# Memory attention on one core: straight code for the middle quads, both sets of transposes ahead of the odd update, memory adds couple by couple

## Chip, cores and metric

One Trainium2 chip; the program runs on 1 core. The metric is the device time of one execution in microseconds (us); the granted TensorE clock stands in the profile as a share of full speed (1.00 is 2.4 GHz, 0.50 is 1.2 GHz).

## The reference

Two transformer layers over x of 2048 x 256 in fp32, each an attention and a feed-forward block with layer norms. The change touches only the first block, the memory attention, with 16 heads of 128 and segments of 64 rows that are scanned in order:

```python
def step(carry, seg):
    mem, z = carry
    qq, kk, vv = seg
    sigma_q = jax.nn.elu(qq) + 1.0
    scores = jnp.einsum('bhsk,bhtk->bhst', qq, kk) / scale
    scores = jnp.where(causal_mask, scores, -jnp.inf)
    att_dot = jax.nn.softmax(scores, axis=-1) @ vv
    att_mem = sigma_q @ mem / (sigma_q @ z)
    sigma_k = jax.nn.elu(kk) + 1.0
    delta = vv - sigma_k @ mem / (sigma_k @ z)
    mem_new = mem + jnp.einsum('bhsk,bhsv->bhkv', sigma_k, delta)
    z_new = z + sigma_k.sum(axis=-2, keepdims=True).transpose(0, 1, 3, 2)
    att = beta * att_mem + (1.0 - beta) * att_dot
    out = att.reshape(Bsz, SEG, H * DV) @ Wo
    return ((mem_new, z_new), out)
```

Each segment reads the memory that the segment before it has updated.

## The kernel before

`build` runs five phases one after the other: input norm, memory attention, the first feed-forward block with the next projection, the second attention, the last block. Each phase is a block with one instruction stream per engine; the streams are tied together by semaphores.

`phase_memory_attention` works on groups of 4 heads (`G`), that is two couples of two heads (`COUPLES`), in four groups (`GROUPS`). A pair is two neighbouring segments of 64 rows, the even and the odd one, of a group; a group has 16 pairs, in four quads of four (slots 0 to 3). So there are 64 pairs. `pairs` (L428) writes out the order for every engine but SP: the quads 1 and 2 of a group are a hardware loop of two rounds (`Fori`, L435), quads 0 and 3 are written out.

The stream of TensorE for one pair (`pair`, L696): `retrieve` (L629) of the even segment reads the memory with the queries and the keys; `attend` of the pair before; `next_unit(0)`, a third of the projection for the next half (12 matmuls of 256 columns; `unit`); the even `update` (L646), which multiplies sigma_k with the negated delta into `update_ps`; `turn_att` (L658) turns the attention of the pair before in `turn_ps`; `next_unit(1)`; `retrieve` of the odd segment; in slot 0 also `project_out` of the quad before (48 matmuls into `y_ps`); `next_unit(2)`, the values; two transposes of `probs` into `turn_ps` (L722); the odd `update`; four transposes of sigma_k of the next pair into the same `turn_ps` (`turn_sigma`, L618); and the scores of the next pair (`score`, L604). The matmuls have four tile forms, which the profile shows by rows and columns: 128*128 for projections and transposes, 64*128 for updates, 128*64 for reads and scores, 64*64 for `attend`.

`scores_ps` and `y_ps` are the halves of one PSUM bank. So in slot 0 the scores wait until ACT has copied `y_ps` (`copy_y`, L788). ACT's order at the end of a pair: copy of the turned probs (`probs_t`, L828), `read_memory` (L769, four copies into `from_memory`), in slot 0 `copy_y`, then the copies of the values.

DVE subtracts the update from the memory (`update`, L891): for the even segment in one instruction (L896, 516 elements), for the odd one in two, by halves (L900, 258 elements each), with one signal (`memory_ready`) behind the second. The next pair's even `retrieve` waits for that signal and for `from_memory_ready`.

Of the kernel before, what the change touches and what calls it, by code (L numbers as in the profile page):

```python
# [314 lines left out]
def phase_memory_attention(nc, core, y_out, sigmoids, first_weights, w_q, w_k, w_v, w_o, betas, side_mask):  # L315
# [5 lines left out]
    with ExitStack() as ctx:  # L321
# [26 lines left out]
        sigma_k = m.sb("sigma_k", [P, 2, COUPLES, DH])  # L348
# [8 lines left out]
        scores_ps, y_ps = scores_y_ps[:, 0, :], scores_y_ps[:, 1, :]  # L357
        rows_ps = m.ps("rows_ps", [P, 2, 512])
# [26 lines left out]
        updated, memory_ready = Beat(m, "updated", 2), Beat(m, "memory_ready", 2)  # L385
# [42 lines left out]
        def pairs(eng, pair):  # L428

            def body(g, i, kind):  # L430
                for b in range(2):
                    for p in range(2):
                        pair(Pair(g, i, b, p, kind))
            def middle(g):
                with eng.Fori(1, QUADS - 1) as i:  # L435
                    body(g, i, "middle")
            body(0, 0, "first")
            for g in range(GROUPS - 1):
                middle(g)
                body(g, QUADS - 1, "switch")  # L440
                body(g + 1, 0, "middle")
            middle(GROUPS - 1)
            body(GROUPS - 1, QUADS - 1, "last")
# [121 lines left out]
        def _(pe):  # L565
# [38 lines left out]
            def score(n, h, b, p, y_before=None):  # L604
                if p == 0:
                    raw_copied.wait(pe, h)
                if y_before is not None:
                    y_copied.wait(pe, y_before)
                masked.wait_before(pe, n)
                for i in range(COUPLES):  # L610
                    for seg in (EVEN, ODD):
                        for a in range(2):
                            at = (2 * i + BLOCK[seg][a]) * SEG
                            mm = pe.matmul(scores_ps[HALF_ROWS[a], at:at + SEG], q_t[b][:, i, a, p, seg, :], k_t[b][:, i, a, p, seg, :],
                                           start=True, stop=True)
                mm.then_inc(scored.sem, 1)

            def turn_sigma(n, h, b, p):  # L618

                if p == 0:  # L620
                    sigma_ready.wait(pe, h)
                probs_t_ready.wait_before(pe, n)
                for seg in (EVEN, ODD):
                    for i in range(COUPLES):
                        keys = sigma_kt[b][:, i, p, 2 * seg:2 * seg + 2, :].rearrange("p a c -> p (a c)")
                        mm = pe.transpose(turn_ps[:, seg * COUPLES + i, :], keys, core.ident[:])
                mm.then_inc(sigma_turned.sem, 1)

            def retrieve(x, seg):  # L629
                if seg == EVEN:  # L630
                    memory_ready.wait_before(pe, x.n)
                    from_memory_ready.wait_before(pe, x.n)
                else:
                    memory_ready.wait(pe, x.n, 1)
                for i in range(COUPLES):
                    for a in range(2):
                        pe.matmul(read_of(query_read(BLOCK[seg][a], i))[HALF_ROWS[a], :], sigma_q[x.b][:, i, a, x.p, seg, :],  # L637
                                  memory[:, a, i, :], start=True, stop=True)
                for i in range(COUPLES):
# [6 lines left out]
            def update(n, seg):  # L646
# [4 lines left out]
                for i in range(COUPLES):  # L651
                    for half, rows in enumerate(HALF_ROWS):
                        last = pe.matmul(update_ps[:, half, i, :], sigma_k[rows, seg, i, :], neg_delta[rows, i, :], start=True, stop=True)  # L653
# [42 lines left out]
            def pair(x):  # L696
# [14 lines left out]
                update(x.n, EVEN)  # L711
# [8 lines left out]
                att_lo_ready.wait_before(pe, x.n)  # L720
                for i in range(COUPLES):
                    mm = pe.transpose(turn_ps[:, i, :], probs[:, i, :, :].rearrange("p b c -> p (b c)"), core.ident[:])  # L722
                mm.then_inc(probs_turned.sem, 1)
                update(x.n, ODD)
                if x.has_next_pair:
                    turn_sigma(x.n + 1, x.next_h, x.next_b, 1 - x.p)
                    score(x.n + 1, x.next_h, x.next_b, 1 - x.p, x.q - 1 if x.slot == 0 and not x.first else None)
# [9 lines left out]
        def _(act):  # L737
# [65 lines left out]
            def pair(x):  # L803
# [5 lines left out]
                act.activation(sigma_k[:].rearrange("p s i d -> p (s i d)"), turn_ps[:].rearrange("p a b -> p (a b)"),  # L809
# [15 lines left out]
                if x.before_switch:  # L825
                    split_weights(x.g + 1, 1)
                probs_turned.wait(act, x.n)
                act.activation(probs_t[:].rearrange("p i b c -> p (i b c)"), turn_ps[:, 0:COUPLES, :].rearrange("p a b -> p (a b)"),  # L828
                               ACT.Copy).then_inc(probs_t_ready.sem, 1)
                read_memory(x.n)  # L830
                if x.slot == 0 and not x.first:
                    copy_y(x.q - 1)
                next_unit(2)
# [8 lines left out]
        def _(dve):  # L842
# [48 lines left out]
            def update(x, seg):  # L891
                updated.wait(dve, x.n, seg + 1)
                if seg == ODD and x.group_ends:
                    reset_memory().then_inc(memory_ready.sem, 1)
                elif seg == EVEN:
                    dve.tensor_tensor(memory[:], memory[:], update_ps, ALU.subtract).then_inc(memory_ready.sem, 1)  # L896
                else:
                    for half in range(2):
                        a = HOME[seg][half]
                        last = dve.tensor_tensor(memory[:, a], memory[:, a], update_ps[:, half], ALU.subtract)  # L900
                    last.then_inc(memory_ready.sem, 1)
# [1303 lines left out]
```

## Time and profile before

| what | value |
|---|---|
| median of 3 runs | 1791.42 us (1780.54 to 1792.1) |
| profiled execution: device time | 1794.3 us |
| its span, first to last instruction | 1792.6 us |
| mean granted clock of TensorE | 0.931 |
| TensorE busy | 1586.3 us, 88% of the span |
| ACT busy | 1075.5 us, 60% |
| DVE busy | 1014.5 us, 57% |
| POOL busy | 522.3 us, 29% |

Busy times are sums over all phases. A row of the timeline has the start in us from the beginning of the span, the duration, the engine, the line of the kernel, the operation, output and inputs with the tile form, and how many like instructions are taken together; in brackets the idle time of the engine before it and what ended it. PE is TensorE's matmul, PEld its weight load, PEldq the queue that issues it. Matmuls overlap, so the distance between two starts is the time that a group takes.

### The profile page before, as it was taken

The numbers are of one execution on the slowest core, as the hardware profiler recorded it, in microseconds if no ns is written. First come the engines' busy times: TensorE is split into PE (matmuls) and PEld (weight loads), VectorE is DVE, ScalarE is ACT, GpSimd is POOL, SyncE is SP. The second block draws the span as 40 slices with busy tenths as digits, with TensorE's granted clock in tenths as the row PEclk, the third lists the DMA queues.
The fourth block names the chain that finished last, engine by engine and source line by source line (L and its number), as shares of the span: only waits on it lengthen the run. The fifth ranks groups of instructions, "written<-read, shape, count | busy, mean of one in ns | idle before, by whom it ended". The sixth has DMA issues, their size and how long they took to land. (4 is left out here: it accounts for less than half of the span.)

```text
span 1792.6 us, 40238 instructions
## 1 busy us (share of the span) xinstructions
PE 1586.3 (88%) x14992; PEld 1183.4 (66%) x14992; DVE 1014.5 (57%) x2173; ACT 1075.5 (60%) x2636; POOL 522.3 (29%) x947
## 2 busy tenths in 40 slices
PE   2899999999999999998499977888899999959886
PEld 2788888888888888886377764343333333238775
DVE  5555566556555555564354535677788887024442
ACT  2766777767766776674443331267777878634332
POOL 2233233333232333331542210132234111034332
PEclk9899999999999999999699986599999999559998
DMA  6100001000100000000502427012200000000000
GB/s 224 45 5 4 4 10 40 5 3 10 43 5 3 4 13 5 1 3 4 171 1 95 147 88 256 8 32 60 61 20 2 1 2 2 1 10 1 13 13 24
DMA packets 47484, 64.47 MB, mean 36 GB/s; under 512 B 6208, under 2 KB 29152, under 8 KB 46816
## 3 DMA queue, kind: packets, MB, share of 16 engines
q1 hardware_dynamic: 39648, 51.20, 8.5%
q10 hardware_dynamic: 7680, 11.14, 2.0%
q8 instruction: 104, 1.70, 0.4%
q14 instruction: 52, 0.43, 0.1%
HBM read 41.08 MB, written 20.99 MB: 35 GB/s over the span
## 5 line engine op out<-in xcount | busy, mean ns | idle before, releaser
L1894 ACT ACTIVATE att_probs<-att_keyed_ps 128x512 f32<-128x512 f32 (+3 forms) x640 | 306.7, 532 | 143.0 <-PE att_keyed_ps L1802 129.4
L1903 DVE TENSOR_REDUCE att_maxima<-att_rows_ps 128x2 f32<-128x1024 f32 (+3 forms) x320 | 334.4, 1063 | 77.2 <-PE att_rows_ps L1787 41.3
L1821 PE MATMUL att_out_ps<-att_probs,values_v_ones 128*32 128x256 f32 (+1 forms) x2304 | 194.6, 413 | 4.7 <-ACT att_out_t L1877 4.3
L534 POOL TENSOR_TENSOR mem_v_rest<-mem_v,mem_beta_rest 128x512 f32<-128x512 f32 x64 | 82.1, 1284 | 303.7 <-DVE mem_probs L917 286.0
L559 POOL TENSOR_TENSOR mem_weighted_memory<-mem_from_memory,mem_beta 128x512 f32<-128x512 f32 x64 | 81.8, 1277 | 235.2 <-ACT mem_from_memory L776 235.2
L900 DVE TENSOR_TENSOR mem_memory<-mem_memory,mem_rows_ps 128x258 f32<-128x258 f32 x120 | 45.4, 420 | 144.5 <-PE mem_rows_ps L653 144.5
L828 ACT ACTIVATE mem_probs_t<-mem_turn_ps 128x256 f32<-128x256 f32 x64 | 24.5, 383 | 156.9 <-PE mem_turn_ps L722 156.9
L1821 PEld LDWEIGHTS att_out_ps<-att_probs,values_v_ones 128*32 128x32 f32 x2304 | 48.1, 113 | 82.1 <-ACT att_probs L1894 46.7
L896 DVE TENSOR_TENSOR mem_memory<-mem_memory,mem_rows_ps 128x516 f32<-128x516 f32 x64 | 44.3, 692 | 92.5 <-PE mem_rows_ps L653 92.5
L653 PE MATMUL mem_rows_ps<-mem_neg_delta,mem_sigma_k 64*128 64x129 f32 x1024 | 91.6, 297 | 3.2 <-DVE mem_att L924 1.9
L591 PE MATMUL mem_proj_ps<-mem_v_hi,mem_keyed_hi 128*128 128x256 f32 x256 | 77.7, 303 | 10.9 <-DVE mem_sigma L869 7.5
L816 ACT ACTIVATE mem_probs<-mem_probs,mem_neg_max 128x64 f32<-128x64 f32 x256 | 86.0, 337 | 2.1
L637 PE MATMUL mem_read_ps<-mem_memory,mem_sigma 128*64 128x129 f32 x1024 | 84.2, 284 | 2.6 <-issue 2.1
L600 PE MATMUL mem_proj_ps<-core_xt_hi,mem_k_hi 128*128 128x256 f32 (+1 forms) x256 | 80.0, 312 | 7.4 <-DVE mem_v_lo L849 7.4
L1700 POOL TENSOR_SCALAR_AFFINE_SELECT att_probs<-att_probs 128x256 f32<-128x256 f32 x128 | 51.0, 406 | 119.5 <-ACT att_probs L1894 119.1
L767 ACT ACTIVATE mem_exp_min<-mem_exp_min 128x512 f32<-128x512 f32 x128 | 81.0, 633 | 4.0
L653 PEld LDWEIGHTS mem_rows_ps<-mem_neg_delta,mem_sigma_k 64*128 64x128 f32 x1024 | 67.3, 186 | 24.3 <-issue 19.1
L882 DVE SCALAR_TENSOR_TENSOR mem_neg_delta<-mem_read_ps,mem_inv_den,mem_v 128x128 f32<-128x128 f32 x256 | 78.2, 347 | 4.9 <-DVE mem_inv_den L877 0.3
L642 PE MATMUL mem_read_ps<-mem_memory,mem_sigma 128*64 128x129 f32 x1024 | 79.0, 273 | 0.0
L1271 DVE SCALAR_TENSOR_TENSOR back_hidden<-back_up_ps,back_up_scales,back_silu 128x512 f32<-128x512 f32 x32 | 24.0, 749 | 96.0 <-ACT back_silu L1253 96.0
L600 PE MATMUL mem_proj_ps<-core_xt_hi,mem_q_hi 128*128 128x256 f32 (+1 forms) x256 | 77.4, 303 | 0.0
L765 ACT ACTIVATE mem_exp_min<-mem_proj_ps 128x512 f32<-128x512 f32 x128 | 75.7, 592 | 0.0
(294 smaller groups left out, 4694.5 us busy)
## 6 DMA issues: line engine op xcount, KB each, us to landing
q_parts<-front_parts SPq DMA_DIRECT2D x24, 256.0 KB
stacks_k_rest<-k_parts SPq DMA_DIRECT2D x24, 256.0 KB, 9.1
k_parts<-front_parts SPq DMA_DIRECT2D x18, 256.0 KB
stacks_q_odd<-q_parts ACTq DMA_DIRECT2D x16, 256.0 KB, 5.1
in_x<-L_attn_x SPq DMA_DIRECT2D x4, 512.0 KB, 5.6
raw_k<-L_attn_Wk SPq DMA_DIRECT2D x4, 512.0 KB, 4.7
raw_q<-L_attn_Wq SPq DMA_DIRECT2D x4, 512.0 KB, 5.5
raw_v<-L_attn_Wv SPq DMA_DIRECT2D x4, 512.0 KB, 6.7
```

The source lines that it names most:

```text
L534: pool.tensor_tensor(v_rest[b][:, p], v[b][:, p], beta_rest[:], ALU.mult).then_inc(v_rest_ready.sem, 1)
L559: pool.tensor_tensor(weighted_memory[:], from_memory[:], beta[:].unsqueeze(1).to_broadcast([P, 2, COUPLES, DH]), ALU.mult).then_inc(memory ...
L600: last = pe.matmul(bank[:, a * HALF:(a + 1) * HALF], w[:, k, head], x(k), start=(k == 0 and i == 0), stop=(k == KD - 1 and i == 2))
L637: pe.matmul(read_of(query_read(BLOCK[seg][a], i))[HALF_ROWS[a], :], sigma_q[x.b][:, i, a, x.p, seg, :], memory[:, a, i, :], start=True, st ...
L642: last = pe.matmul(read_of(key_read(i))[HALF_ROWS[rows], :], sigma_kt[x.b][:, i, x.p, PLACE[a][seg], :], memory[:, a, i, :], start=True, s ...
L653: last = pe.matmul(update_ps[:, half, i, :], sigma_k[rows, seg, i, :], neg_delta[rows, i, :], start=True, stop=True)
L767: act.activation(exp_min[:, s % 2, :], exp_min[:, s % 2, :], ACT.Exp, scale=-1.0).then_inc(exped.sem, 1)
L816: e = act.activation(flat[:, at, :], flat[:, at, :], ACT.Exp, bias=neg_max[:, at:at + 1], scale=DH ** -0.5, accum_out=row_sum[:, at:at + 1])
L882: last = dve.scalar_tensor_tensor(out=neg_delta[:, i, 0:DH], in0=read_of(key_read(i))[:, 0:DH], scalar=inv_den[:, 0, i:i + 1], in1=v[x.b][ ...
L1821: last = pe.matmul(out_ps[2 * HD * i:2 * HD * (i + 1), low:high], v_ones.weights(kb, side * PAIRS1 + 2 * g + hp), probs[:, s % 3, hp, side ...
L1894: act.activation(probs[:, s % 3, i // SIDES, i % SIDES, off:CHUNK], keyed_ps[:, (G * s + i) % 3, off:CHUNK], ACT.Exp, scale=HD ** -0.5).th ...
L1903: dve.reduce_max(maxima[:, :, hp, r, kc], rows_ps[:, place_of["rows", 2 * t + hp] % 2, :, 0:width], AX_X).then_inc(rows_read, 1)
```

## The change

1. `pairs` writes out quads 1 and 2 of each group; no hardware loop is left in the streams of TensorE, ACT, DVE and POOL (SP keeps its own).
2. The probs transposes go to `y_ps` (as `probs_turn_ps`), not to `turn_ps`. The sigma transposes follow directly behind them, and the odd `update` comes after both. `sigma_k` has two buffers, by slot.
3. The waits follow: sigma transposes wait for the keys' part of `sigma_ready` and for `att_lo_ready`; scores wait for `probs_t_ready`; in slot 0 the probs transposes wait for `y_copied`, and no longer the scores. ACT copies y before it waits for the turned probs.
4. DVE's odd update goes by couples (each 2 x 129 elements, both halves of one couple) with a signal for each. The even `retrieve` takes queries and keys couple by couple and waits for each couple's signal.

```diff
-        sigma_k = m.sb("sigma_k", [P, 2, COUPLES, DH])
+        sigma_k = [m.sb(f"sigma_k{b}", [P, 2, COUPLES, DH]) for b in range(2)]
...
+        probs_turn_ps = y_ps.rearrange("p (i c) -> p i c", c=P)
...
-        updated, memory_ready = Beat(m, "updated", 2), Beat(m, "memory_ready", 2)
+        updated, memory_ready = Beat(m, "updated", 2), Beat(m, "memory_ready", 1 + COUPLES)
...
             def middle(g):
-                with eng.Fori(1, QUADS - 1) as i:
+                for i in range(1, QUADS - 1):
                     body(g, i, "middle")
...
-            def score(n, h, b, p, y_before=None):
+            def score(n, h, b, p):
                 if p == 0:
                     raw_copied.wait(pe, h)
-                if y_before is not None:
-                    y_copied.wait(pe, y_before)
+                probs_t_ready.wait_before(pe, n)
                 masked.wait_before(pe, n)
...
-                if p == 0:
-                    sigma_ready.wait(pe, h)
-                probs_t_ready.wait_before(pe, n)
+                sigma_ready.wait(pe, h, 2 * p + 1)
+                att_lo_ready.wait_before(pe, n, 2)
...
                 if seg == EVEN:
-                    memory_ready.wait_before(pe, x.n)
                     from_memory_ready.wait_before(pe, x.n)
                 else:
                     memory_ready.wait(pe, x.n, 1)
                 for i in range(COUPLES):
+                    if seg == EVEN:
+                        memory_ready.wait_before(pe, x.n, COUPLES - i)
                     for a in range(2):
                         pe.matmul(read_of(query_read(BLOCK[seg][a], i))[HALF_ROWS[a], :], sigma_q[x.b][:, i, a, x.p, seg, :],
                                   memory[:, a, i, :], start=True, stop=True)
-                for i in range(COUPLES):
                     for rows in range(2):
...
                 probs_ready.wait(pe, x.n)
-                att_lo_ready.wait_before(pe, x.n)
+                if x.slot == 0 and not x.first:
+                    y_copied.wait(pe, x.q - 1)
                 for i in range(COUPLES):
-                    mm = pe.transpose(turn_ps[:, i, :], probs[:, i, :, :].rearrange("p b c -> p (b c)"), core.ident[:])
+                    mm = pe.transpose(probs_turn_ps[:, i, :], probs[:, i, :, :].rearrange("p b c -> p (b c)"), core.ident[:])
                 mm.then_inc(probs_turned.sem, 1)
-                update(x.n, ODD)
                 if x.has_next_pair:
                     turn_sigma(x.n + 1, x.next_h, x.next_b, 1 - x.p)
-                    score(x.n + 1, x.next_h, x.next_b, 1 - x.p, x.q - 1 if x.slot == 0 and not x.first else None)
+                update(x.n, ODD, x.slot)
+                if x.has_next_pair:
+                    score(x.n + 1, x.next_h, x.next_b, 1 - x.p)
...
-                probs_turned.wait(act, x.n)
-                act.activation(probs_t[:].rearrange("p i b c -> p (i b c)"), turn_ps[:, 0:COUPLES, :].rearrange("p a b -> p (a b)"),
-                               ACT.Copy).then_inc(probs_t_ready.sem, 1)
-                read_memory(x.n)
                 if x.slot == 0 and not x.first:
                     copy_y(x.q - 1)
+                probs_turned.wait(act, x.n)
+                act.activation(probs_t[:].rearrange("p i b c -> p (i b c)"), y_ps, ACT.Copy).then_inc(probs_t_ready.sem, 1)
+                read_memory(x.n)
...
                 if seg == ODD and x.group_ends:
-                    reset_memory().then_inc(memory_ready.sem, 1)
+                    reset_memory().then_inc(memory_ready.sem, COUPLES)
...
-                    for half in range(2):
-                        a = HOME[seg][half]
-                        last = dve.tensor_tensor(memory[:, a], memory[:, a], update_ps[:, half], ALU.subtract)
-                    last.then_inc(memory_ready.sem, 1)
+                    for i in range(COUPLES):
+                        dve.tensor_tensor(memory[:, :, i], memory[:, :, i], update_ps[:, 1::-1, i],
+                                          ALU.subtract).then_inc(memory_ready.sem, 1)
```

## Rows read from the trace of the kernel before

**Rows 1.** Busy time by stretch: length, engines' busy time, granted clock, DMA.

```profile
301.45:400.70 99.25, 97.27 (x1106) 85.35 (x1106) 55.54 (x152) 69.21 (x203) 31.66 (x65) 1.00 0.01 4
```

**Rows 2.** Timeline of TensorE, end of a plain straight pair into the next.

```profile
398.60 0.38 PE L722 MATMUL mem_turn_ps<-core_ident,mem_probs 128*128 128x128 f32 x2
398.91 0.72 PE L653 MATMUL mem_rows_ps<-mem_neg_delta,mem_sigma_k 64*128 64x129 f32 x8
399.56 0.66 PE L626 MATMUL mem_turn_ps<-core_ident,mem_sigma 128*128 128x128 f32 x4
400.14 0.69 PE L614 MATMUL mem_scores_y_ps<-mem_k_t,mem_q_t 128*64 128x64 f32 x16
400.69 0.66 PE L637 MATMUL mem_read_ps<-mem_memory,mem_sigma 128*64 128x129 f32 x8
401.15 0.64 PE L642 MATMUL mem_read_ps<-mem_memory,mem_sigma 128*64 128x129 f32 x8
...
404.58 0.66 PE L662 MATMUL mem_turn_ps<-core_ident,mem_att 128*128 128x128 f32 x4
404.99 0.36 PE L600 MATMUL mem_proj_ps<-core_xt_hi,mem_q_hi 128*128 128x256 f32 x1
```

**Rows 3.** Timeline of ACT and DVE beside it.

```profile
399.30 1.14 ACT L776 ACTIVATE mem_from_memory<-mem_read_ps,mem_inv_den 128x128 f32<-128x128 f32 x4
...
399.68 0.76 DVE L900 TENSOR_TENSOR mem_memory<-mem_memory,mem_rows_ps 128x258 f32<-128x258 f32 x2 [1.05 <-PE mem_rows_ps L653]
```

**Rows 4.** Timeline of TensorE: even reads that begin stretches, one with its scores.

```profile
104.40 0.44 PE L637 MATMUL mem_read_ps<-mem_memory,mem_sigma 128*64 128x129 f32 x4
...
203.07 0.44 PE L637 MATMUL mem_read_ps<-mem_memory,mem_sigma 128*64 128x129 f32 x4
...
252.99 0.39 PE L637 MATMUL mem_read_ps<-mem_memory,mem_sigma 128*64 128x129 f32 x4
...
300.74 0.69 PE L614 MATMUL mem_scores_y_ps<-mem_k_t,mem_q_t 128*64 128x64 f32 x16
301.45 0.33 PE L637 MATMUL mem_read_ps<-mem_memory,mem_sigma 128*64 128x129 f32 x2
```

**Rows 5.** Instructions of line 600: count, ns min/median/max, first and last start.

```profile
L600 PEldq FUSED_REGOPS  x768: 64/74/83, 105.6 to 790.2; - x192
```

**Rows 6.** Waits of TensorE: us in total, times, longest.

```profile
PE mem_scores_y_ps L614 <- ACT mem_y_stage L791: 8.9, 15, 0.6
```

**Rows 7.** Timeline of TensorE and ACT, end of a slot 0 pair.

```profile
413.33 0.28 PE L591 MATMUL mem_proj_ps<-mem_v_hi,mem_keyed_hi 128*128 128x256 f32 x1
...
414.76 0.38 PE L722 MATMUL mem_turn_ps<-core_ident,mem_probs 128*128 128x128 f32 x2
...
415.18 0.38 ACT L828 ACTIVATE mem_probs_t<-mem_turn_ps 128x256 f32<-128x256 f32 x1 [6.74 <-PE mem_turn_ps L722]
...
416.46 0.41 ACT L791 ACTIVATE mem_y_stage<-mem_scores_y_ps 128x256 f32<-128x256 f32 x1
...
416.93 0.45 PE L614 MATMUL mem_scores_y_ps<-mem_k_t,mem_q_t 128*64 128x64 f32 x8 [0.55 <-ACT mem_y_stage L791]
```

**Rows 8.** Group of line 900: count, busy us, mean ns, idle before.

```profile
L900 DVE TENSOR_TENSOR mem_memory<-mem_memory,mem_rows_ps 128x258 f32<-128x258 f32 x120 | 45.4, 420 | 144.5 <-PE mem_rows_ps L653 144.5
```

**Rows 9.** Timeline of DVE and TensorE at three hand-overs.

```profile
427.34 0.75 DVE L900 TENSOR_TENSOR mem_memory<-mem_memory,mem_rows_ps 128x258 f32<-128x258 f32 x2
428.35 0.52 PE L637 MATMUL mem_read_ps<-mem_memory,mem_sigma 128*64 128x129 f32 x5 [0.18 <-issue]
...
826.24 0.69 DVE L896 TENSOR_TENSOR mem_memory<-mem_memory,mem_rows_ps 128x516 f32<-128x516 f32 x1 [0.85 <-PE mem_rows_ps L653]
826.98 0.66 PE L637 MATMUL mem_read_ps<-mem_memory,mem_sigma 128*64 128x129 f32 x8 [0.20 <-DVE mem_memory L896]
...
827.45 0.69 DVE L929 TENSOR_TENSOR mem_att_lo<-mem_turn_ps,mem_att_hi 128x512 fp32r<-128x512 f32 x1
828.29 0.41 PE L722 MATMUL mem_turn_ps<-core_ident,mem_probs 128*128 128x128 f32 x2 [0.20 <-DVE mem_att_lo L929]
```

More of the change, by code:

```diff
@@ L644, in retrieve, with update @@
                 last.then_inc(retrieved.sem, 1)
-            def update(n, seg):
+            def update(n, seg, slot):
                 if seg == EVEN:
@@ L652, in update @@
                     for half, rows in enumerate(HALF_ROWS):
-                        last = pe.matmul(update_ps[:, half, i, :], sigma_k[rows, seg, i, :], neg_delta[rows, i, :], start=True, stop=True)
+                        last = pe.matmul(update_ps[:, half, i, :], sigma_k[slot % 2][rows, seg, i, :], neg_delta[rows, i, :], start=True, stop=True)
                 last.then_inc(updated.sem, 1)
@@ L710, in pair @@
                 next_unit(0)
-                update(x.n, EVEN)
+                update(x.n, EVEN, x.slot)
                 if not x.first:
@@ L808, in pair @@
                 sigma_turned.wait(act, x.n)
-                act.activation(sigma_k[:].rearrange("p s i d -> p (s i d)"), turn_ps[:].rearrange("p a b -> p (a b)"),
+                act.activation(sigma_k[x.slot % 2][:].rearrange("p s i d -> p (s i d)"), turn_ps[:].rearrange("p a b -> p (a b)"),
                                ACT.Copy).then_inc(sigma_k_ready.sem, 1)
```

## The prediction

> **What bounds the kernel now.** I read the page's engine totals and its 40 slices first (in which part of the span TensorE is full), then the busy time by stretch, then the timeline of a few pairs of the memory-attention phase, then the waits. In a stretch of eight pairs TensorE is busy 97.27 of 99.25 us at a granted clock of 1.00 (2.4 GHz), ACT 69.21, DVE 55.54, POOL 31.66 [rows 1]. So inside this phase TensorE's own sequence sets the pace: what is worth anything is a TensorE gap, a TensorE instruction, or a new wait of TensorE. A faster ACT or DVE is worth nothing in itself. The change touches this phase alone; the phases behind it start later or earlier by what this one gains.
>
> A plain pair at its end [rows 2], counted from the start of the two probs transposes (398.60): odd update at 0.31, sigma transposes at 0.96, scores at 1.54, next pair's even reads at 2.09. Beside it, the memory add on DVE runs from 1.08 to 1.84 and ACT's from_memory ends at 1.84 [rows 3]: both are done 0.25 before the reads, so they are just hidden by the transposes and the scores that lie between.
>
> **The change, part by part.**
>
> *The loop over middle quads becomes straight code.* In the loops TensorE's queue works 768 register operations of 74 ns, 24 in each of the 32 looped pairs [rows 5]. The price is read by stretch. A straight quad runs from 252.99 to 301.45, 48.46 us, of which its last pair loses 0.16 on the way into the loop (scores to reads 0.71 instead of 0.55) [rows 2, 4]. Eight straight pairs are thus 2 x 48.30 = 96.60. Looped, eight pairs take 203.07 - 104.40 = 98.67 in the first group and 400.69 - 301.45 = 99.24 in the second [rows 2, 4]; the four groups lie between these, mean 98.95. 4 x 2.35 + 4 x 0.16 = 10.0 us saved. Half of all pairs already run as straight code at the lower price, so I expect no new cost from more of it; the bounds are 0 and 4 x 2.64 + 0.64 = 11.2. ACT, DVE and POOL lose their loops too: hidden, they have room.
>
> *The wait for the copy of y.* Once per quad the scores of the next pair wait for ACT's copy of y (0.55 us idle at 416.93): 8.9 us in 15 waits [rows 6, 7]. The change has ACT copy y before it waits for the probs transposes, and TensorE wait for it ahead of these. Before them ACT had been idle 6.74 us [rows 7], and y is complete when the unit of 12 matmuls behind it starts (413.33); the transposes begin at 414.76, so the 0.41 us copy fits into 1.43 us [rows 7]. Behind the moved wait on TensorE stand the transposes and all that follow, but nothing is late. All 8.9 us are saved; if the cover were gone, the wait would come back at its old size. The copy's place behind from_memory is empty afterwards, which helps the v copies that follow.
>
> *Transposes side by side.* Six transposes of one tile form now follow each other. Four that are followed by work of the same form take 0.41 (404.58 to 404.99), 0.103 each; two that are followed by the 64-row update take 0.31, so the change of form costs 0.105; four followed by the scores take 0.58, which makes it 0.17 there [rows 2]. After: 6 x 0.103 + 0.105 puts the update at 0.72, its 0.65 puts the scores at 1.37, their 0.55 puts TensorE at the reads at 1.92, 0.17 earlier than now. That alone would be 10.5 us in 63 pairs.
>
> *But the memory add moves along with the update.* DVE starts 0.77 after the update's first matmul (398.91 to 399.68) [rows 2, 3], so now at 1.49. One add of 258 elements takes 420 ns [rows 8] and two take 0.76 together [rows 3], so couple 0 is complete at 1.91, couple 1 at 2.25. The reads of couple 0 need 1.91 plus the hand-over from DVE to TensorE. Three rows show a hand-over [rows 9]: 0.05 with TensorE empty (add ends 826.93, reads 826.98), 0.15 where TensorE waited only shortly (828.14 to 828.29), 0.26 straight behind scores (428.09 to 428.35). I take 0.15, the middle one, since the block here is short: reads at 2.06, 0.03 earlier than now. The ends are 1.96 (0.13 gained) and 2.17 (0.08 lost). Over 63 pairs: 1.9 us gained, between +8.2 and -5.0. Couple 1 comes at 2.25 + 0.15 = 2.40, and the first half of the reads (400.69 to 401.15, [rows 2]) lasts 0.46, to 2.52: covered. from_memory at 1.84 + 0.15 is earlier than couple 0. So the freed mode change is mostly handed back as a wait for couple 0.
>
> *The signal of each add.* No row of before shows two adds that both signal. Bounds: nothing, or the second add starts only when the first has ended, 2.33 instead of 2.25, still covered; I take nothing. Two adds in 0.76 where one takes 0.42 means that the second starts 0.34 after the first, while the first still runs [rows 3, 8]; that is what covers couple 1.
> The Trainium skill speaks against this (VectorE: DVE Perf Modes, The DRAIN you can't avoid): the next DVE operation begins only after a drain of about the operation's duration less 266 ns. By that, as an estimate, the second add would start 0.57 after the first, couple 1 would come 0.11 too late, and 63 pairs would lose 6.9 us. The trace of before shows otherwise by its 0.76, and decides. The same section says that a semaphore after each operation adds nothing to a semaphore after the last; no run here shows that yet.
>
> *The other waits.* Scores now wait for ACT's copy of the turned probs: it starts 0.42 behind the transposes and lasts 0.38 [rows 7], so 0.80 against scores at 1.37. Sigma transposes wait only for the keys' half; the queries' half is still waited for ahead of the reads. Two buffers of sigma_k cost nothing. Two or three more wait instructions per pair sit in TensorE's queue while it works; I put them at nothing; at most, by the smallest hand-over of 0.05 [rows 9], three would cost 0.15 per pair, 9.5 us, which is inside the range below. The regrouped reads have the same instructions.
>
> **Sum.** 10.0 + 8.9 + 1.9 = 20.8 us. The profiled execution took 1794.3 us (span 1792.6), so 1773.5; the median of the runs is 1791.42, 2.9 below it, so on that scale 1770.6. I say 1771.
>
> **Rivals**, on the scale of the median.
> 1. The hand-over is 0.05: reads at 1.96, 8.2 instead of 1.9: 1764. For: the same reads behind a DVE add at 826.98. Against: there TensorE had run empty.
> 2. The hand-over is 0.26: 5.0 lost instead of 1.9 gained: 1777.5, within 1%. For: 428.35 is the same wait straight behind scores. Against: it is one place of three alike, and DVE was late for another reason there.
> 3. Straight code brings nothing (what the register operations cost comes back as waiting for instructions): 10.0 less, 1780.6, within 1%. Against: the straight quad at 252.99.
> 4. Slower: the adds by couple, which step through PSUM backwards and through memory with gaps, take as long as the add of all 516 elements, 0.69 [rows 9]. Couple 0 would be complete at 2.18, handed over at 2.44; couple 1 at 2.79 + 0.26 = 3.05, 0.11 after the first half of the reads (taken as 0.50). 0.46 lost in each of 63 pairs is 29.0 us against the 18.9 of loop and copy: 1794.3 - 18.9 + 29.0 - 2.9 = 1801.5. It turns slower than before from about 0.61 us for one add. Against: the adds of 258 and 516 elements differ as their sizes do [rows 8, 9], and the wider one already reads PSUM across two banks.
>
> **How the numbers follow.** Forecast (hand-over 0.10 to 0.20, thus 1768 to 1774) 0.50; rival 1 0.18; rival 2 0.18; rival 3 0.10; rival 4 0.04. A change of 1% (17.9 us, below 1773.5) is about what a measurement of this kernel can tell from none. Faster by more: 0.45 of the forecast's 0.50 and rival 1, 0.63. Within 1%: the rest of it and rivals 2 and 3, 0.33. Slower: 0.04. The range 1760 to 1782 takes in rivals 1 to 3 with the few us by which runs differ.
>
> **What would show it.** Right: no register operations on TensorE's queue, eight pairs of any group in some 96 us; no wait of scores on the copy of y; one transposes stretch of 0.72 ahead of the update; a short wait of the even reads on DVE's add, about 0.1 us; two adds still 0.76 apart from start to end. Wrong: even reads that start later than 2.2 behind the first transposes, a stretch of straight code with idle that nothing explains, or adds that last over 0.5 us each.

## The result, and the profile after

The changed kernel took 1784.42 us, median of 23 runs (1764.7 to 1825.92); the kernel before, beside it, 1796.47 (23 runs, 1780.06 to 1843.88). Over the executions that lie within 1.5% of the fastest of their kernel, the ratio is 0.992, with an interval of 0.9894 to 0.9946: some 0.8% faster, less than 1%, where 1771 was forecast (before at 1791.42). The gain in the memory attention is there, but smaller than the sum said; part of it is then hidden by TensorE's granted clock in later phases, which differs from one execution to the next, in both kernels. The profiled execution of the changed kernel took 1825.92 us at a mean clock of 0.894, so only its memory attention, at 1.00, is read from it; the late phases are read from profiles of the same kernel at 0.915 and 0.918.

How long the memory attention lasts is read here, for every kernel, from one row: the instructions of line 637, one of the two read lines of `retrieve`, with the start of the first and of the last of them. Before, then after (count, ns min/median/max, first and last start):

```profile
L637 PE MATMUL mem_read_ps<-mem_memory,mem_sigma x1024: 271/274/325, 63.1 to 835.4; 128*64 128x129 f32 x171
```

```profile
L637 PE MATMUL mem_read_ps<-mem_memory,mem_sigma x1024: 271/273/325, 62.3 to 817.8; 128*64 128x129 f32 x171
```

835.4 - 63.1 = 772.3 has become 755.5, 16.8 us less; forecast were 20.8. (The expectations below count from the first even reads to the last, which comes to 4.6 or 4.7 us less: 767.7 before, 750.8 after.) Eight pairs of the second group, quads 1 and 2, as in [rows 1], are now (length, busy us of PE, PEld, DVE, ACT and POOL with counts, granted clock, DMA share, GB/s):

```profile
296.79:392.42 95.63, 95.56 (x1105) 85.10 (x1105) 54.58 (x153) 69.32 (x203) 31.89 (x65) 1.00 0.02 5
```

3.6 us less than [rows 1], and the "some 96" that the prediction named. The register operations of [rows 5] are gone from the trace. TensorE shows 95.56 of 95.63 us busy and thus hardly any idle; that it waits in here all the same is seen only from starts. A plain pair's end, which answers to [rows 2] and [rows 3]:

```profile
321.41 0.38 PE L722 MATMUL mem_scores_y_ps<-core_ident,mem_probs 128*128 128x128 f32 x2
...
321.63 0.60 PE L625 MATMUL mem_turn_ps<-core_ident,mem_sigma 128*128 128x128 f32 x4
321.83 0.38 ACT L831 ACTIVATE mem_probs_t<-mem_scores_y_ps 128x256 f32<-128x256 f32 x1 [1.13 <-PE mem_scores_y_ps L722]
322.11 1.14 ACT L777 ACTIVATE mem_from_memory<-mem_read_ps,mem_inv_den 128x128 f32<-128x128 f32 x4
322.16 0.72 PE L652 MATMUL mem_rows_ps<-mem_neg_delta,mem_sigma_k 64*128 64x129 f32 x8
322.80 0.69 PE L614 MATMUL mem_scores_y_ps<-mem_k_t,mem_q_t 128*64 128x64 f32 x16
322.92 0.76 DVE L899 TENSOR_TENSOR mem_memory<-mem_memory,mem_rows_ps 128x258 f32<-128x258 f32 x2 [1.50 <-PE mem_rows_ps L652]
...
323.50 0.44 PE L637 MATMUL mem_read_ps<-mem_memory,mem_sigma 128*64 128x129 f32 x4
```

From the first probs transpose: sigma transposes at 0.22, odd update at 0.75, scores at 1.39, reads at 2.09. So the transposes did move together (update at 0.75; 0.72 was worked out), but the reads begin at 2.09 exactly as before [rows 2]. From scores to reads it is 0.70 where it was 0.55. from_memory ends at 1.84, 0.25 ahead of the reads; couple 0's add starts at 1.51 and, at 0.42 for one [rows 8], ends at 1.93, 0.16 ahead. Which of the two holds the reads can't be told from this row: that is what the experiments are for.

The end of a slot 0 pair, which answers to [rows 7]:

```profile
309.62 0.39 ACT L792 ACTIVATE mem_y_stage<-mem_scores_y_ps 128x256 f32<-128x256 f32 x1 [5.09 <-PE mem_scores_y_ps L670]
...
310.86 0.38 PE L722 MATMUL mem_scores_y_ps<-core_ident,mem_probs 128*128 128x128 f32 x2
```

The copy of y is over 0.85 us before the transposes, and the wait of [rows 6] no longer stands among the waits. One wait of TensorE in this phase grew, for the low part of the value weights where a group gives way to the next. Before, then after (us in total, times, longest):

```profile
PE mem_proj_ps L591 <- DVE mem_v_lo L849: 3.4, 3, 1.1
```

```profile
PE mem_proj_ps L592 <- DVE mem_v_lo L849: 4.7, 3, 1.6
```

### The profile page after: what moved, and what is told of

Same layout as the page of the kernel before. It is cut to its first block and busy times, and to the rows that moved or that the text cites. A ratio compares the mean times of both kernels' runs of the same rounds, so it can differ in the third digit from the quotient of the medians.

```text
span 1824.2 us, 37774 instructions
## 1 busy us (share of the span) xinstructions
PE 1633.6 (90%) x14992; PEld 1201.6 (66%) x14992; DVE 1012.1 (55%) x2173; ACT 1075.7 (59%) x2636; POOL 521.3 (29%) x947
## 5 line engine op out<-in xcount | busy, mean ns | idle before, releaser
L1820 PE MATMUL att_out_ps<-att_probs,values_v_ones 128*32 128x256 f32 (+1 forms) x2304 | 219.0, 460 | 2.3 <-ACT att_out_t L1876 2.3
L637 PE MATMUL mem_read_ps<-mem_memory,mem_sigma 128*64 128x129 f32 x1024 | 108.3, 284 | 2.1 <-DVE mem_memory L889 0.7
L641 PE MATMUL mem_read_ps<-mem_memory,mem_sigma 128*64 128x129 f32 x1024 | 103.5, 273 | 0.0
L601 PE MATMUL mem_proj_ps<-core_xt_hi,mem_k_hi 128*128 128x256 f32 x256 | 79.2, 309 | 7.4 <-DVE mem_v_lo L849 7.4
L601 PE MATMUL mem_proj_ps<-core_xt_hi,mem_q_hi 128*128 128x256 f32 x256 | 77.6, 303 | 0.0
L670 PE MATMUL mem_scores_y_ps<-mem_o_hi,mem_att_hi 128*128 128x256 f32 x256 | 74.5, 291 | 1.4 <-DVE mem_att_lo L928 1.4
```

Source lines behind the costliest of these rows:

```text
L601: last = pe.matmul(bank[:, a * HALF:(a + 1) * HALF], w[:, k, head], x(k), start=(k == 0 and i == 0), stop=(k == KD - 1 and i == 2))
L641: last = pe.matmul(read_of(key_read(i))[HALF_ROWS[rows], :], sigma_kt[x.b][:, i, x.p, PLACE[a][seg], :], memory[:, a, i, :], start=True, s ...
L1820: last = pe.matmul(out_ps[2 * HD * i:2 * HD * (i + 1), low:high], v_ones.weights(kb, side * PAIRS1 + 2 * g + hp), probs[:, s % 3, hp, side ...
```

## The experiments

**Each part by itself.** Four kernels: the changed one again; before with the loops written out; before with the copy of y moved; before with both of these, that is the change without its side-by-side order and adds by couple.

```diff
straight:
-                with eng.Fori(1, QUADS - 1) as i:
+                for i in range(1, QUADS - 1):
copy_early:
+                if x.slot == 0 and not x.first:
+                    copy_y(x.q - 1)
                 probs_turned.wait(act, x.n)
...
                 read_memory(x.n)
-                if x.slot == 0 and not x.first:
-                    copy_y(x.q - 1)
```

> The changed kernel once more, for a profile of a run at the usual granted clock. The memory-attention stretch (first to last even reads, 767.7 us before, 750.8 after) does not hang on the run: 750.8 within 0.5. If the rest of the program is untouched by the change, the device time is 16 to 18 us under the kernel before in runs of like clock; if the later phases lose something by it, the span outside the stretch is longer than before by 2 us or more at the same mean clock.

> The kernel before with the middle quads written out, nothing else. By the prediction's term: the stretch of 767.7 us gets 10.0 shorter, to 757.7, no register operations are left on TensorE's queue, and plain pairs take 10.5 us everywhere. By the rival (straight code costs what the loop did): it stays above 765.

> The kernel before with ACT's copy of y moved ahead of its wait for the turned probs, nothing else. By the prediction's term: the 15 waits of the scores go, 8.9 us, the stretch takes 758.8. If something else is late behind them (the memory add or from_memory hold the next reads), only 8 us or less go.

> Both of these, the transposes and the adds as before. If the transposes side by side and the adds by couple bring nothing (my theory now: the mode change that they save comes back as a wait of the even reads), the stretch is as long as the changed kernel's, 750 to 751, and the device times of the two are the same. If they bring the 1.9 us of the prediction, this one takes 752 to 753; if they lose, it is under 750.

The line-637 rows of straight, copy_early and straight_copy, in this order:

```profile
L637 PE MATMUL mem_read_ps<-mem_memory,mem_sigma x1024: 271/274/324, 62.7 to 825.2; 128*64 128x129 f32 x171
```

```profile
L637 PE MATMUL mem_read_ps<-mem_memory,mem_sigma x1024: 271/274/324, 62.4 to 824.6; 128*64 128x129 f32 x171
```

```profile
L637 PE MATMUL mem_read_ps<-mem_memory,mem_sigma x1024: 271/274/324, 63.4 to 817.6; 128*64 128x129 f32 x171
```

Against before's 772.3: loops out 762.5 (9.8 less, forecast 10.0), copy moved 762.2 (10.1 less, forecast 8.9), both 754.2 (18.1 less, forecast 18.9). The changed kernel took 755.5 again. So two of the three terms hold almost to the microsecond, and the third, transposes side by side with adds by couple, turns from a gain of 1.9 into a loss of 1.3. That is the size by which the wait for the value weights grew: straight_copy shows 3.4 us of it, as before, the changed kernel 4.7. The plain pairs take 10.55 us from transposes to transposes in both.

By their times this could not be seen: the changed kernel again took 1796.66 (ratio 1.0009, 0.9977 to 1.004), straight_copy 1779.63 (0.9911, 0.9862 to 0.9961), straight 1799.38 and copy_early 1795.23 in one run each, with before at 1794.98. More on that below.

**What holds the even reads.** Four edits of the changed kernel: from_memory ahead of the copy of the turned probs; the odd adds cut to their last column; both (these two kernels leave out the rest of the odd update of the memory); and the odd adds by halves again, one signal for all.

```diff
from_memory_first:
+                read_memory(x.n)
                 probs_turned.wait(act, x.n)
...
-                read_memory(x.n)
short_adds:
-                        dve.tensor_tensor(memory[:, :, i], memory[:, :, i], update_ps[:, 1::-1, i],
+                        dve.tensor_tensor(memory[:, :, i, DH:], memory[:, :, i, DH:], update_ps[:, 1::-1, i, DH:],
halves:
-                    for i in range(COUPLES):
...
+                    for half in range(2):
+                        a = HOME[seg][half]
+                        last = dve.tensor_tensor(memory[:, a], memory[:, a], update_ps[:, half], ALU.subtract)
+                    last.then_inc(memory_ready.sem, COUPLES)
```

> The changed kernel, with ACT's four copies into from_memory ahead of its wait for the turned probs, so that they end before the update. Theory A (the even reads wait for from_memory): the reads, now 2.09 us behind the first transposes, come 0.03 earlier, as soon as couple 0 is there (first add ends 1.93, hand-over 0.12 to 0.15), and the stretch shortens by about 1 to 3 us from 750.8. Theory B (they wait for couple 0's add alone): reads stay at 2.09, the stretch at 750.8. If the probs come late to ACT by the new order, the scores move behind 1.40.

> The changed kernel with odd adds that take only the last of the 129 columns of each couple (the odd segment's update of the memory is left out but for the sum of keys), so that DVE's adds last under 0.2 us each and are over before the scores end. Theory A: the reads still wait for from_memory, 2.09 behind the transposes, 0.25 behind its end; the stretch stays at 750.8. Theory B: the reads come at 1.95, where TensorE has issued the scores, 0.14 less in 63 pairs, the stretch takes 742.

> from_memory first and the short adds together (the same part of the memory update is left out): neither is late. Both theories: reads at 1.95, the stretch about 742 us, as long as TensorE's own sequence takes. If the reads stay at 2.09 here too, neither wait holds them and the cost lies in TensorE's own change of tile form.

> The changed kernel with the odd adds by halves and one release behind the second, as in the kernel before. The second add ends 2.28 behind the first transposes; with a hand-over of 0.12 to 0.15 the reads come at 2.40 to 2.43 instead of 2.09, 0.31 to 0.34 later in 60 pairs: the stretch takes 769 to 771, longer than before the change by 2. This is what the adds by couple are worth. If the hand-over were 0.25 here, 2.53 and 777.

The same plain pair's end in each. from_memory_first:

```profile
283.49 1.14 ACT L777 ACTIVATE mem_from_memory<-mem_read_ps,mem_inv_den 128x128 f32<-128x128 f32 x4 [0.17 <-DVE mem_neg_delta L882]
...
284.02 0.38 PE L722 MATMUL mem_scores_y_ps<-core_ident,mem_probs 128*128 128x128 f32 x2
...
285.54 0.76 DVE L899 TENSOR_TENSOR mem_memory<-mem_memory,mem_rows_ps 128x258 f32<-128x258 f32 x2 [1.49 <-PE mem_rows_ps L652]
...
286.11 0.44 PE L637 MATMUL mem_read_ps<-mem_memory,mem_sigma 128*64 128x129 f32 x4
```

short_adds:

```profile
285.06 0.38 PE L722 MATMUL mem_scores_y_ps<-core_ident,mem_probs 128*128 128x128 f32 x2
...
285.76 1.14 ACT L777 ACTIVATE mem_from_memory<-mem_read_ps,mem_inv_den 128x128 f32<-128x128 f32 x4
...
286.57 0.23 DVE L899 TENSOR_TENSOR mem_memory<-mem_memory,mem_rows_ps 128x2 f32<-128x2 f32 x2 [1.50 <-PE mem_rows_ps L652]
...
287.15 0.44 PE L637 MATMUL mem_read_ps<-mem_memory,mem_sigma 128*64 128x129 f32 x4
```

both_away:

```profile
281.04 0.38 PE L722 MATMUL mem_scores_y_ps<-core_ident,mem_probs 128*128 128x128 f32 x2
...
282.43 0.69 PE L614 MATMUL mem_scores_y_ps<-mem_k_t,mem_q_t 128*64 128x64 f32 x16
282.55 0.23 DVE L899 TENSOR_TENSOR mem_memory<-mem_memory,mem_rows_ps 128x2 f32<-128x2 f32 x2 [1.49 <-PE mem_rows_ps L652]
...
282.95 0.39 PE L637 MATMUL mem_read_ps<-mem_memory,mem_sigma 128*64 128x129 f32 x4
```

halves:

```profile
278.60 0.38 PE L722 MATMUL mem_scores_y_ps<-core_ident,mem_probs 128*128 128x128 f32 x2
...
280.11 0.76 DVE L900 TENSOR_TENSOR mem_memory<-mem_memory,mem_rows_ps 128x258 f32<-128x258 f32 x2 [1.49 <-PE mem_rows_ps L652]
...
281.01 0.44 PE L637 MATMUL mem_read_ps<-mem_memory,mem_sigma 128*64 128x129 f32 x4 [0.34 <-DVE mem_memory L900]
```

With from_memory over long before (284.63), the reads still begin at 286.11 - 284.02 = 2.09, now 0.15 behind couple 0's add (285.54 + 0.42). With the adds over early (286.80), they still begin at 2.09, 0.25 behind from_memory (286.90). With both away, at 1.91: the 1.92 that the prediction had worked out for TensorE by itself. So two waits end at the same moment, 0.18 later than TensorE could go on, and taking either away is worth almost nothing. The phase lasts 755.0 in from_memory_first, 755.7 in short_adds and 742.3 in both_away, worked out as above (the last from 63.2 to 805.5): 13 us that neither gives alone. In from_memory_first one thing is gained and one lost: the wait for the value weights falls from 4.7 to 3.3, but in a pair next to a group's end (transposes at 223.90) from_memory itself is late, the probs' copy behind it too, and the scores begin at 2.06 instead of 1.39.

Why 0.25 behind from_memory and 0.15 behind the add? Not because of the engines. TensorE's queue has two wait instructions ahead of the even reads, and the change turned their order round: in before the wait for `memory_ready` stands first and the one for `from_memory_ready` second, in the changed kernel it is the other way (see the diff of `retrieve`). The two wait instructions of one pair in short_adds (reads at 287.15), in from_memory_first (286.11), and in before at the pair of [rows 9] (428.35) and at that of [rows 2] (400.69): count, duration in ns, start of the first and of the second:

```profile
L312 PEldq EVENT_SEMAPHORE  x2: 51/51/51, 286.9 to 287.0; - x2
L312 PEldq EVENT_SEMAPHORE  x2: 51/51/51, 285.4 to 286.0; - x2
L312 PEldq EVENT_SEMAPHORE  x2: 51/51/51, 428.1 to 428.2; - x2
L312 PEldq EVENT_SEMAPHORE  x2: 51/51/51, 400.5 to 400.6; - x2
```

The from_memory that belongs to [rows 9]:

```profile
426.68 1.14 ACT L776 ACTIVATE mem_from_memory<-mem_read_ps,mem_inv_den 128x128 f32<-128x128 f32 x4
```

In short_adds the first wait passes when from_memory ends (286.90), and the second follows only 0.1 later, although the adds had been over since 286.80. In from_memory_first the first had passed at 285.4, and only the second follows the add (285.96). In before at [rows 9] the add is late (428.09) and from_memory long over (427.82); there the add's wait stands first, the other must still be passed, and the add's hand-over is 0.26. So a producer whose wait stands first hands over in about 0.25, one whose wait stands second in about 0.15. DVE's add shows both, and ACT needs no 0.25 of its own: behind its copy of y the scores began after 0.06 [rows 7]. No run turns the order round and changes nothing else.

The times of from_memory_first, 1787.25 (ratio 0.99, 0.9835 to 0.9964), and of the single runs, 1793.81 for short_adds, 1772.18 for both_away and 1801.48 for halves, stand against 1796.4 for before.

halves shows what the adds by couple are for: reads at 2.41, 0.14 behind the second add, and a phase of 773.7 (62.6 to 836.3), 18.2 longer than the changed kernel's and 1.4 longer than before's. Side by side, without the couples, would have cost more than loops and copy bring.

**A shorter first add.** from_memory_first with four adds of 129 elements, a signal for each, and the reads behind each half's own signal.

```diff
                     for i in range(COUPLES):
-                        dve.tensor_tensor(memory[:, :, i], memory[:, :, i], update_ps[:, 1::-1, i],
-                                          ALU.subtract).then_inc(memory_ready.sem, 1)
+                        for a in range(2):
+                            dve.tensor_tensor(memory[:, a, i], memory[:, a, i], update_ps[:, 1 - a, i],
+                                              ALU.subtract).then_inc(memory_ready.sem, 1)
```

> from_memory_first with the odd memory update in four adds of 129 elements (couple by couple, half by half) and a signal for each; the even reads take each half behind its own signal. Theory 1 (with from_memory out of the way the first add and a hand-over of 0.16 set the reads; the first add is shorter by some 0.13): reads at about 1.96 behind the first probs transposes instead of 2.09, the memory attention 5 to 8 us shorter than in from_memory_first. Theory 2 (the four adds together end later than the two, and the last of them sets the pace): the first reads come earlier, but the reads last longer by as much, and the phase is not shorter by over 1 us. Theory 3 (something else than the add holds the reads at 2.09): reads at 2.09 as before.

The pair's end again, and the group of the adds (count, busy us, mean ns):

```profile
282.60 0.38 PE L722 MATMUL mem_scores_y_ps<-core_ident,mem_probs 128*128 128x128 f32 x2
...
284.12 0.88 DVE L900 TENSOR_TENSOR mem_memory<-mem_memory,mem_rows_ps 128x129 f32<-128x129 f32 x4 [1.50 <-PE mem_rows_ps L652]
...
284.56 0.43 PE L637 MATMUL mem_read_ps<-mem_memory,mem_sigma 128*64 128x129 f32 x3
```

```profile
L900 DVE TENSOR_TENSOR mem_memory<-mem_memory,mem_rows_ps 128x129 f32<-128x129 f32 x240 | 53.1, 284 | 169.5 <-PE mem_rows_ps L652 169.5
```

Reads at 1.96, as theory 1 had it: 0.16 behind the first add (284.12 + 0.284). So with from_memory away, it is the add of couple 0 that holds them. But the phase is only 3.4 us shorter than in from_memory_first (751.6, from 62.1 to 813.7), 0.05 in each of 63 pairs of the 0.13 by which the reads begin earlier. Most of the rest goes into reads that last longer, as theory 2 had it: in the plain pair the next matmuls come 1.13 behind the first reads (285.69), in from_memory_first 1.03 (287.14). The time was 1791.82 (ratio 0.9955, 0.9913 to 0.9998).

**The late phases and the clock.** The phase of the second attention takes 445.9 us in before's profile (from the first matmul into its keyed PSUM tile, 1139.3, to the first of the last block, 1585.2), but 464.4 in 'again' (1121.2 to 1585.6), which gives the 17 us back. In between, 304 us pass in each. Stretches of 25 us from the phase's start (columns as above; the granted clock is the third from the end), before, then 'once_more', the changed kernel a third time, whose phase took 467.5:

```profile
1139.30:1164.30 25.00, 23.95 (x155) 10.50 (x153) 16.29 (x19) 11.84 (x29) 6.30 (x16) 0.50 0.01 2
1164.30:1189.30 25.00, 21.90 (x250) 10.69 (x249) 19.50 (x25) 16.89 (x44) 10.93 (x36) 1.00 0.01 2
1189.30:1214.30 25.00, 22.08 (x247) 9.76 (x241) 19.54 (x24) 18.39 (x40) 6.96 (x26) 1.00 0.28 76
```

```profile
1123.50:1148.50 25.00, 23.95 (x155) 10.56 (x153) 16.35 (x19) 11.84 (x29) 6.28 (x16) 0.50 0.01 1
1148.50:1173.50 25.00, 23.49 (x187) 10.63 (x185) 15.28 (x20) 13.54 (x34) 9.35 (x33) 0.64 0.01 2
1173.50:1198.50 25.00, 24.28 (x169) 10.32 (x165) 14.25 (x17) 13.49 (x28) 3.23 (x13) 0.59 0.07 21
1198.50:1223.50 25.00, 22.31 (x242) 9.72 (x245) 19.43 (x25) 17.62 (x39) 6.89 (x23) 1.00 0.29 80
```

The first stretch is alike in both, 155 matmuls at 0.50 (1.2 GHz), with TensorE busy; then before gets 1.00 (2.4 GHz) and the changed kernel 0.64 and 0.59, in which it gets through 187 and 169 matmuls instead of 250 and 247, and 1.00 only in the fourth. (In 'again' the first three stood at 0.64, 0.50 and 0.59.) Does this hang on the moment at which the phase begins? The very last pair's probs transposes, issued 30, 60 or 90 times, move it:

```diff
pad_18 (30 and 60 pairs of transposes in pad_6 and pad_12):
-                for i in range(COUPLES):
+                for i in [k % COUPLES for k in range(COUPLES if x.has_next_pair else 180)]:
                     mm = pe.transpose(probs_turn_ps[:, i, :], probs[:, i, :, :].rearrange("p b c -> p (b c)"), core.ident[:])
```

> The changed kernel a third time, beside the three that follow. Its memory attention ended 17 us earlier than before's, but the second attention phase took 464.4 us in the run 'again' where before's took 445.9; TensorE's granted clock stood at 0.50 for about 75 us at the phase's start there, for 25 us in before. Theory A (what the phase costs hangs on the moment at which it begins, so it is fixed for one kernel on one chip): again about 464 us, and a time near 1796. Theory B (it varies from execution to execution by chance): 436 to 497 us, with runs of the same kernel spread alike.

> The changed kernel, with the two transposes of probs of the very last pair issued 30 times over, some 6 us of TensorE work that change no value and move all later phases by 6 us. Theory A (the moment at which the second attention begins decides on its clock): the phase starts near 1127 and takes another length than 464 us by more than 5 us, either way (the run 'straight', which began at 1128.2, took 462.1; 'copy_early', at 1132.4, took 452.2); the time is not that of the changed kernel plus 6. Theory B (chance, or the kernel's code): the same length within 5 us, the time 6 us longer.

> The same with 60 times, some 12 us. Theory A: the phase starts near 1133 and takes about 452 us, as in 'copy_early' (1132.4), so the time is that of the changed kernel or less, although 12 us of work were added. Theory B: 464 us, and 12 us longer.

> The same with 90 times, some 18 us: the second attention begins where before's does, near 1139. Theory A: it takes about 446 to 453 us, as in before (1139.3) and 'halves' (1140.0); the whole run takes as long as the changed kernel without the added work, within 3 us. Theory B: 464 us, and 18 us longer, 1814.

In pad_12 the phase begins at 1133.9 and took 461.7 us, not 452; in pad_18 it begins at 1141.2, 2 us from before's moment, and took 470.3, not 446 to 453 (pad_6 474.0, once_more 467.5; pad_6 and pad_18 were profiled at 0.911 and 0.914, below their middle clocks). pad_18's median lies 22 us above once_more's beside it, not within 3. Theory A falls. And Theory B is right only in part: the times (1791.7 once more, 1791.9, 1805.71 and 1813.65) hold executions at many clocks. Each execution has its mean granted clock listed, and that orders them: at 0.930 to 0.935, 37 executions of before average 1793.7 us, 10 of the changed kernel 1777.2; at 0.915 to 0.918, 10 of before 1814.2 and 11 of the changed one 1796.8. One slope fits all kernels, 12.6 us for each 0.01 of clock, with a scatter of 1.3 us over 176 executions at 0.905 or more (71 of before, and those in the table). Against before, at one and the same clock (with two standard errors):

| kernel | executions | against before, us |
|---|---|---|
| before, in the place of a tried kernel (see below) | 9 | +0.5 +- 0.9 |
| changed | 41 | -17.1 +- 0.5 |
| straight_copy | 10 | -18.7 +- 0.9 |
| from_memory_first | 4 | -18.3 +- 1.3 |
| quarters | 12 | -19.8 +- 0.8 |
| pad_6, pad_12, pad_18 | 10, 10, 9 | -10.5, -3.9, +3.9, each +- 0.9 |

These are the shares of the memory attention again, to within 1 us (16.8, 18.1, 17.3 and 20.7 by the line-637 rows), and added work counts in full. What remains is which clock an execution gets. In the middle it is 0.931 for before (80 executions) and 0.918 for the changed kernel (47); the means, 0.926 and 0.920, lie closer, and both kernels have executions from below 0.9 to above 0.94. To see whether that comes from the place of a tried kernel among the runs, before was run in that place:

> The kernel before in the place of a tried kernel, beside its own runs. If the lower granted clock of the changed kernel's executions comes from the place in the order of runs: the mean clock of these executions also lies near 0.92 in the middle, the median near 1805 to 1812. If it comes from the kernel: the middle clock is 0.931 and the median 1793 to 1796, as in the runs beside it.

> The changed kernel beside the two others. At equal granted clock 17 us below before: 1777 at 0.931, 1796 at 0.917. Its middle clock is 0.92 if the kernel makes the difference, and that of before_itself if the place does.

before_itself: 0.930 in the middle, 1797.91 us (ratio 1.0009, 0.997 to 1.0049). changed_beside: 0.918, 1795.43, in only four executions. So, as far as ten and four executions tell, the lower clock goes with the kernel, not with the place; the moment at which the late phase begins doesn't explain it, its code is the same in all, and why the clock differs stays open. straight_copy lies between them, at 0.928.

## Why the prediction was wrong, and where it was right

- *TensorE's sequence sets the pace of the phase:* right. Every gain and loss above is a gap or an instruction of TensorE.
- *Loops, 10.0 us:* right, 9.8 in straight. A straight pair costs the same whether it stood in a loop before or not.
- *The wait for y, 8.9 us:* right; 10.1 alone, 18.1 together with the loops (18.9 forecast). Nothing behind the moved wait was late.
- *Transposes side by side, 1.9 us:* the step that failed, twice. First, "from_memory at 1.84 + 0.15 is earlier than couple 0". The 0.15 was put on from_memory, whose wait the change itself moved ahead of the couple's wait in TensorE's queue; for the first of two waits the hand-over is 0.25 (short_adds). So from_memory lets the reads go at 2.09 and not at 1.99, as late as couple 0. The rows of before held the sign of it: the 0.26 of [rows 9] is the hand-over of a first wait, and the 0.25 by which the add and from_memory were done before the reads [rows 2, 3] was no slack but this hand-over, since TensorE passed its two waits only at 400.5 and 400.6, behind both ends (400.44). From scores to reads before took 0.55, where both_away needs 0.52: a hold of 0.03. Couple 0's own term was right: 2.06 forecast, 2.09 found behind a hand-over of 0.15 to 0.16. By this the term is 0 instead of 1.9. Second, the wait for the value weights at the switch of a group, which the prediction did not look at, grew by 1.3 us; from_memory ahead of the probs' copy takes that back, but why it grew stays open. Together 3.2 us of the 4.0 that the phase is short of the sum; the copy and the loops, 0.8 less than forecast, are the rest.
- *Adds by couple at 0.42 each, two in 0.76, the signal for nothing:* right; 0.76 again. The Trainium skill (VectorE: DVE Perf Modes, The DRAIN you can't avoid) says that a semaphore after each operation costs nothing over one after the last; the trace agrees, with 0.76 in both kernels. The prediction took a drain from there, by which the second add would start 0.57 after the first. The same section of the Trainium skill adds that a next operation which is not held starts earlier, and this fits the trace: 0.34 from one 0.42 add to the next, and 0.20 between the 0.284 adds of quarters ((0.88 - 0.284) / 3).
- *Rival 4 (slow adds), rival 3 (straight code brings nothing):* ruled out by the 0.76 and by straight. Rival 2 is out too: it put 0.26 on the add and the reads at 2.17; they came at 2.09, 0.15 to 0.16 behind the add. The 0.26 itself was real, but belongs to the wait that stands first, which is now from_memory's.
- *1771 on the scale of the median:* the larger part of the miss. At 0.930 to 0.935 the changed kernel takes 1777.2; its median of 1784.42 lies 7.2 above, at a middle clock of 0.925 in those runs, 0.006 lower, which by 12.6 us for 0.01 makes 7.6. The prediction carried every microsecond of one phase through to the end, because the phases behind it "start later or earlier by what this one gains". Their own length, which varies by more than the whole gain, had no term and no width in the range. Of the 13.4 us between 1771 and 1784.42, 7.2 are this clock, some 4 the phase, and some 2 come from the 1791.42 of three executions that the sum started from, where before takes 1793.7 at 0.930 to 0.935.

## What to carry to other kernels

Where two producers release one instruction, look at the order of their waits in the consumer's queue and work out each with the hand-over of its place: here the first of two waits cost 0.1 more than the second. If both then end within a few hundredths of a microsecond, plan to move both, since either alone brings nothing (0.5 and -0.2 us here, both 13). A wait can hide behind the modelled end of the matmuls ahead of it: TensorE was busy for 95.56 of 95.63 us with a hold of 0.18 in nearly every pair, so compare the distances of starts with and without the suspect. And before a change of 1% in one phase is judged by medians, compare executions at equal granted clock, or the phase by itself.

## What the runs showed of the hardware

- With two wait instructions ahead of TensorE's reads, the reads begin about 0.25 us behind the instruction that releases the first (ACT's from_memory in short_adds; 0.26 behind DVE's add in before), and 0.14 to 0.16 behind the one that releases the second (DVE's add in from_memory_first, halves and quarters).
- Waits that end together do not add: 0.18 us was held twice over.
- Mean granted clock per execution ran from 0.893 to 0.944 for one and the same kernel, and 0.01 of it is 12.6 us of this program. The second attention began at 0.50 in both profiles shown, and was at 1.00 in the second stretch of 25 us in the one, only in the fourth in the other.
- The kernel before was granted more clock in its middle execution than the faster kernels (0.931 against 0.918 to 0.928); the ranges overlap, and the reason is not known.
